# Half of the Gram products of the first layer become running sums on ScalarE, VectorE and GpSimd

**Profiler page.** How to read it: one execution, slowest core, us unless ns; L and a number is a source line. 1 busy time by engine, 2 the same in 40 slices (tenths; PEclk the granted TensorE clock), 3 DMA queues, 4 the chain that set the end, 5 groups by cost and what they waited for, 6 DMA issues and landing times. The chain is left out here.

```text
span 6691.1 us, 144257 instructions
## 1 busy us (share of the span) xinstructions
PE 5749.4 (86%) x51796; PEld 5262.7 (79%) x51796; DVE 4552.6 (68%) x5284; ACT 3640.7 (54%) x4872; POOL 4150.8 (62%) x3608
## 2 busy tenths in 40 slices
PE   6789999999999999999995368888888888888887
PEld 5678888888888888888884368788888888787887
DVE  6367777777777777777773786676776666666653
ACT  5555555555555555555541445555555555555554
POOL 0146666666666666666667687677776777676651
PEclk8899999999999999999998689999999999999999
DMA  5356676666766667666656469999999999999987
GB/s 129 125 156 207 201 219 200 206 201 206 214 204 202 200 204 214 204 202 201 198 169 174 130 170 252 251 261 262 263 266 256 255 266 258 255 259 252 262 246 216
DMA packets 1239334, 1441.35 MB, mean 215 GB/s; under 512 B 142960, under 2 KB 1025396, under 8 KB 1238516
## 3 DMA queue, kind: packets, MB, share of 16 engines
q1 hardware_dynamic: 1238516, 1431.07, 75.5%
HBM read 999.09 MB, written 431.64 MB: 214 GB/s over the span
## 5 line engine op out<-in xcount | busy, mean ns | idle before, releaser
L1257 PE MATMUL psC<-wide,xhl 128*128 128x256 bf16 x6144 | 1052.5, 282 | 57.9 <-DMA wide<-toeplitz_wide 40.7
L1254 PE MATMUL psC<-wide,xhl 128*128 128x192 bf16 x6144 | 873.3, 252 | 0.0
L1187 POOL TENSOR_TENSOR stage<-stage,nrow 128x1024 f32<-128x1024 f32 x240 | 612.0, 2550 | 387.5 <-DMA stage<-x_by_block_row 377.8
L1204 POOL COPY down<-xhl 48x448 f32<-48x448 f32 x512 | 516.0, 1008 | 491.7 <-PE psC L1263 387.5
L813 POOL TENSOR_TENSOR y<-y,grow 128x1024 f32<-128x1024 f32 x256 | 603.6, 2358 | 323.7 <-DVE y L657 323.7
L1348 ACT ACTIVATE xhl<-psC 128x512 f32<-128x512 f32 x512 | 303.6, 599 | 694.7 <-PE psC L1263 693.1
L824 POOL TENSOR_TENSOR q<-q,qinv 128x1024 f32<-128x1024 f32 x256 | 489.9, 1914 | 307.4 <-DVE qinv L731 307.4
L1263 PE MATMUL psC<-narrow,down 128*128 128x96 bf16 x6144 | 536.4, 212 | 164.6 <-POOL down L1207 95.2
L657 DVE TENSOR_TENSOR y<-psProj,rstd 128x1024 f32<-128x1024 f32 x256 | 313.6, 1225 | 515.6 <-POOL rstd L805 515.6
L1455 DVE SCALAR_TENSOR_TENSOR xhl<-xhl,psC 128x512 f32<-128x512 f32 x512 | 346.9, 680 | 465.9 <-ACT xhl L1348 465.7
L1254 PEld LDWEIGHTS psC<-wide,xhl 128*128 128x128 bf16 x6144 | 644.6, 116 | 17.6
(11 more groups left out here) (181 smaller groups left out, 14591.1 us busy)
## 6 DMA issues: line engine op xcount, KB each, us to landing
wide<-toeplitz_wide SPq DMA_DIRECT2D x1024, 140.0 KB, 5.9
xa<-in_x SPq DMA_DIRECT2D x256, 512.0 KB, 4.7
xb<-in_x SPq DMA_DIRECT2D x256, 512.0 KB, 3.8
xc<-in_x SPq DMA_DIRECT2D x256, 512.0 KB, 5.7
x_rows<-xc SPq DMA_DIRECT2D x256, 512.0 KB
res<-x_rows SPq DMA_DIRECT2D x256, 512.0 KB, 9.0
out<-res SPq DMA_DIRECT2D x256, 512.0 KB, 8.0
stage<-x_by_block_row SPq DMA_DIRECT2D x225, 512.0 KB, 9.0
```

Source lines behind the costliest of these rows:

```text
L1187: nc.gpsimd.tensor_tensor(v, v, nrow[:, 0:1, :].to_broadcast([P, NP_, C]), ALU.mult).then_inc(s_scaled, 1)
L1204: nc.gpsimd.tensor_copy(dst[lo, :, :, 0:last], src[lo, :, 0:NQ, CW:])
L1254: nc.tensor.matmul(dst[:, :, :, 2:], lhs, tab[:, :, 32 + part * 12:44 + part * 12], start=False, stop=False)
L1257: nc.tensor.matmul(dst, lhs, tab[:, :, part * 16:part * 16 + 16], start=(n == 0), stop=False)
```

**Timings so far.**

- median of 3 runs: 6668.7 us (6665.32 to 6675.22)
- profiled execution, its time: 6692.88 us
- its span: 6691.1 us
- PE (TensorE matmuls) busy: 5749.4 us (86%)
- DVE (VectorE) busy: 4552.6 us (68%)
- POOL (GpSimd) busy: 4150.8 us (62%)
- ACT (ScalarE) busy: 3640.7 us (54%)

**Task.**

```python
# x: (16, 128, 128, 128) float32
def _linear_attention(x, w_qkv, w_out, b_out, g_ln, b_ln):
    q, k, v = split(einsum('bxyc,cf->bxyf', x, w_qkv))       # 4 heads of 32
    q = softmax(q, axis=-2) * scale                          # over the 32 of a head
    k = softmax(k, axis=-1)                                  # over all positions of an image
    context = einsum('bhdn,bhen->bhde', k, v)
    out = einsum('bhde,bhdn->bhen', context, q)
    out = einsum('bxyf,fc->bxyc', out, w_out) + b_out
    return layer_norm(out) * g_ln + b_ln
def _gn(v, G=32, eps=1e-5):      # mean and variance over positions and 4 channels
    g = v.reshape(B_, H_, W_, G, C_ // G)
    m = mean(g, axis=(1, 2, 4)); s = var(g, axis=(1, 2, 4))
    return ((g - m) / sqrt(s + eps)).reshape(v.shape)
x = x + _linear_attention(_gn(x), ...)
x = x + _L1_conv_ref(_gn(x), ...)   # this _gn needs sum and sum of squares of each channel
```

**Patch.** Of the 8 tiles of 128 positions in a chunk, the first TG = 4 stay with the Gram matmul. For the other 4, GpSimd adds the chunk to a running array of sums (acc1), ScalarE squares it (sq), and VectorE adds the squares to a second running array (acc2). Once per image TensorE turns both arrays into columns by 4 + 4 matmuls with a column of ones. Beside that, ScalarE's square of x, which gives the first statistics, reads xT rather than PSUM and comes a step later; add_up moves from behind the sum of q to the start of the next step; the norm chain moves ahead of scale_rows; and several small operations of VectorE take another form (tensor_scalar for tensor_tensor and scalar_tensor_tensor).

```diff
@@ -255,6 +255,8 @@
     CHUNKS = IMGS * NCH
     W1 = C + 1
     BK = 96
+    TG = 4
+    TS = TPC - TG
     STORES = [16 * n for n in (4, 7, 4, 7)]
     with ExitStack() as ctx:
         sb = lambda n, s, d=F32: ctx.enter_context(nc.sbuf_tensor(n, s, d))
@@ -308,6 +310,9 @@
         norm_old = sb("norm_old", [P, 2])
         gram = sb("gram", [P, C])
         gsum = sb("gsum", [P, 2])
+        sq = sb("x1_squared", [P, TS, C])
+        acc1 = sb("x1_sum", [P, TS, C])
+        acc2 = sb("x1_square_sum", [P, TS, C])
         psR = [ps(f"psR{k}", [P, CT]) for k in range(2)]
         psO = ps("psProj", [P, CT])
         psC = ps("psCtx", [P, 512])
@@ -360,9 +365,15 @@
         s_y = sem("b_y")
         s_yg = sem("b_y_gained")
...
@@ -414,6 +425,8 @@
                         if not isinstance(img, int) or gc + 1 >= 4:
                             sp.wait_ge(s_store[k], img * (STORES[k] * NCH // 4) + (n + 1) // 4 * STORES[k])
                         sp.wait_ge(g_done, upto(gc - 2))
+                        sp.wait_ge(s_acc1, upto(gc - 2))
+                        sp.wait_ge(s_sq, upto(gc - 2))
                         sp.dma_start(xc[k][:, :, 0:C], x_chunk(img + (n + 1) // NCH, (n + 1) % NCH)
                                      ).then_inc(s_xc[k], 16)
                     if live(img, gc - 2):
@@ -465,10 +478,20 @@
                 if m == 0:
                     pe.wait_ge(g_taken, img)
                 v = xc[m % 4]
-                for t in range(TPC):
+                for t in range(TG):
                     mm = nc.tensor.matmul(psG[:, 0:W1], v[:, t, 0:C], v[:, t, :],
-                                          start=(m == 0 and t == 0), stop=(m == NCH - 1 and t == TPC - 1))
+                                          start=(m == 0 and t == 0), stop=False)
                 mm.then_inc(g_done, 1)
+
+            def turn_sums(img):
+                pe.wait_ge(s_acc1, img * NCH)
+                pe.wait_ge(s_acc2, img * NCH)
+                one = xc[0][:, 0, C:W1]
+                for t in range(TS):
+                    nc.tensor.matmul(psG[:, C:W1], acc1[:, t, :], one, start=False, stop=(t == TS - 1))
+                for t in range(TS):
+                    mm = nc.tensor.matmul(psG[:, W1:W1 + 1], acc2[:, t, :], one, start=(t == 0), stop=(t == TS - 1))
+                mm.then_inc(s_fin, 1)
 
             def turn_ek(n, ga, gb):
                 pe.wait_ge(k_exped, gb)
@@ -580,11 +603,17 @@
                                          ).then_inc(s_m, 1)
                     if live(img, ga):
                         turn_x(img, n, ga, gb)
+                    if n == 2 and image_live(img - 1):
+                        turn_sums(img)
 
             all_images(pe, image)
 
         @block.scalar
         def _(act):
+            def square(n, count):
+                act.wait_ge(t_taken, count)
+                return nc.scalar.activation(junk[:], xT[n][:], ACT.Square, accum_out=part_sums[:, 1, n:n + 1])
+
             def image(img, steps):
                 for n in range(steps):
                     ga, gb, gc = indices(img, n)
@@ -599,6 +628,12 @@
                         act.wait_ge(q_subbed, gb)
                         v = q[(n - 1) % 2]
                         nc.scalar.activation(v[:], v[:], ACT.Exp).then_inc(s_qexp, 1)
+                    if live(img, ga - 1) and n:
+                        square(n - 1, ga)
+                    if live(img, gc - 3):
+                        act.wait_ge(s_x1, gc - 2)
+                        act.wait_ge(s_acc2, upto(gc - 3))
+                        nc.scalar.activation(sq[:], xc[(n - 3) % 4][:, TG:, 0:C], ACT.Square).then_inc(s_sq, 1)
                     if live(img, gb):
                         act.wait_ge(s_nmax, gb + 1)
                         act.wait_ge(e_ready, upto(gb))
@@ -621,10 +656,10 @@
                         act.wait_ge(q_ready, upto(gb + 1))
                         if image_live(img + 1):
                             act.wait_ge(s_red, img + 2)
-                        src = psR[n % 2][:]
-                        nc.scalar.activation(junk[:], src, ACT.Square, accum_out=part_sums[:, 1, n:n + 1])
-                        nc.scalar.activation(xT[n][:], src, ACT.Identity, accum_out=part_sums[:, 0, n:n + 1]
+                        nc.scalar.activation(xT[n][:], psR[n % 2][:], ACT.Identity, accum_out=part_sums[:, 0, n:n + 1]
                                              ).then_inc(t_taken, 1)
+                        if n == NCH - 1:
+                            square(n, ga + 1).then_inc(s_sq0, 1)
 
             all_images(act, image)
 
@@ -657,8 +692,9 @@
                 nc.vector.tensor_tensor(y[:], psO[:].rearrange("p (t c) -> p t c", c=C), rs, ALU.mult
                                         ).then_inc(s_y, 1)
 
-            def reduce_sums(gb):
+            def reduce_sums(img, gb):
                 dve.wait_ge(t_taken, gb + NCH)
+                dve.wait_ge(s_sq0, img + 2)
                 nc.vector.tensor_reduce(sums1[:], part_sums[:], AX.X, ALU.add).then_inc(s_red, 1)
 
             def norm_weights(img, gb):
@@ -666,14 +702,14 @@
                 dve.wait_ge(s_stat, img + 2)
                 nc.vector.tensor_copy(stat[:], psC[:, 128:130]).then_inc(s_st, 1)
                 dve.wait_ge(s_st, base + 1)
-                nc.vector.tensor_tensor(var[:], stat[:, 0:1], stat[:, 0:1], ALU.mult).then_inc(s_st, 1)
+                nc.vector.tensor_scalar(var[:], stat[:, 0:1], stat[:, 0:1], -1.0, ALU.mult, ALU.mult).then_inc(s_st, 1)
                 dve.wait_ge(s_st, base + 2)
-                nc.vector.tensor_tensor(var[:], stat[:, 1:2], var[:], ALU.subtract).then_inc(s_st, 1)
+                nc.vector.tensor_scalar(var[:], var[:], stat[:, 1:2], None, ALU.add).then_inc(s_st, 1)
                 dve.wait_ge(s_st, base + 3)
                 nc.vector.tensor_scalar(var[:], var[:], 0.0, GN_EPS, ALU.max, ALU.add).then_inc(s_st, 1)
                 dve.wait_ge(s_pow, img + 2)
-                nc.vector.scalar_tensor_tensor(norm[:, 1:2], stat[:, 0:1], -1.0, norm[:, 0:1],
-                                               ALU.mult, ALU.mult).then_inc(s_st, 1)
+                nc.vector.tensor_scalar(norm[:, 1:2], stat[:, 0:1], norm[:, 0:1], -1.0, ALU.mult, ALU.mult
+                                        ).then_inc(s_st, 1)
                 dve.wait_ge(q_ready, gb)
                 nc.vector.tensor_scalar(wqk[:], wqkv[:, 0:2 * C], norm[:, 0:1], None, ALU.mult).then_inc(s_wk, 1)
                 dve.wait_ge(s_st, base + 5)
@@ -697,13 +733,12 @@
                 dve.wait_ge(s_split, base + 5)
                 nc.vector.tensor_copy(bk[low, 0, :], tq[low]).then_inc(s_wq, 1)
 
-            def add_up(n, gb):
-                m = (n - 1) % NCH
-                dve.wait_ge(ctx_done, gb)
-                dve.wait_ge(s_corr, gb)
-                dve.wait_ge(acc_done, upto(gb - 1))
-                nc.vector.scalar_tensor_tensor(ksum[:, m + 1:m + 2], ksum[:, m:m + 1], corr[:, m:m + 1],
-                                               ksum_c[:, m:m + 1], ALU.mult, ALU.add)
+            def add_up(m, count):
+                dve.wait_ge(ctx_done, count)
+                dve.wait_ge(s_corr, count)
+                dve.wait_ge(acc_done, upto(count - 1))
+                nc.vector.tensor_scalar(ksum[:, m + 1:m + 2], ksum[:, m:m + 1], corr[:, m:m + 1],
+                                        ksum_c[:, m:m + 1], ALU.mult, ALU.add)
                 nc.vector.scalar_tensor_tensor(acc[:], acc[:], corr[:, m:m + 1], psC[:, 0:C],
                                                ALU.mult, ALU.add).then_inc(acc_done, 1)
 
@@ -719,8 +754,8 @@
                                         ).then_inc(s_nmc, 1)
                 dve.wait_ge(s_nmc, gb + 1)
                 dve.wait_ge(s_nmax, gb)
-                nc.vector.tensor_tensor(nmax[:, n + 1:n + 2], nmax[:, n:n + 1], nmax_c[:, n:n + 1],
-                                        ALU.min).then_inc(s_nmax, 1)
+                nc.vector.tensor_scalar(nmax[:, n + 1:n + 2], nmax_c[:, n:n + 1], nmax[:, n:n + 1], None, ALU.min
+                                        ).then_inc(s_nmax, 1)
 
             def sum_q(n, gb):
                 m = (n - 1) % 2
@@ -740,13 +775,25 @@
                 mx = qmax[:, n % 2, :].unsqueeze(2).to_broadcast([P, TPC * HEADS, DH])
                 nc.vector.tensor_tensor(qv, v, mx, ALU.subtract).then_inc(q_subbed, 1)
 
+            def add_squares(img, n, gc):
+                dve.wait_ge(s_sq, gc - 2)
+                if (n - 4) % NCH == 0:
+                    if image_live(img - 1):
+                        dve.wait_ge(s_fin, img)
+                    nc.vector.tensor_copy(acc2[:], sq[:]).then_inc(s_acc2, 1)
+                else:
+                    dve.wait_ge(s_acc2, gc - 3)
+                    nc.vector.tensor_tensor(acc2[:], acc2[:], sq[:], ALU.add).then_inc(s_acc2, 1)
+
             def take_gram(img, gc):
-                dve.wait_ge(g_done, gc - 2)
+                dve.wait_ge(s_fin, img)
```

(46 more changed lines are left out.)

**Effect.** The kernel now needs 1.3% less time.

The changed kernel took 6588.3 us (median; 6558.5 to 6604.3) against 6671.4 us of the kernel before, a ratio of 0.9871 (95% interval 0.9832 to 0.9910). It is faster, by 83 us; forecast were 219 us.

The account below looks back on a forecast made before the run. TensorE was taken to bound the middle chunks, with GpSimd just under it after the change. Terms of -213 us (chunks), -22 us (image ends, net) and +19 us (last image) sum to -216 us: 6450 us, range 6395 to 6545 us.

Parts of the forecast that it names:

- room for the added work on every engine: Middle chunks: added about 1.2 us on GpSimd, 0.6 us each on VectorE and ScalarE; GpSimd stays just under TensorE's 11.3 us.
- The Gram matmuls that go are worth 0.9 us a chunk: Each chunk: half of the Gram matmuls' 1.79 us on TensorE goes, 0.9 us.
- 0.95 us with the shorter loop through VectorE: Each of 224 chunks of fourteen full images: 0.95 us off, as VectorE's loop loses two additions and ScalarE's square moves.
- The sum for GpSimd, 10.8 us: GpSimd per chunk: 8.2 us work, 1.34 us waiting for y and 1.2 us added make 10.8 us.
- GpSimd's own 1.2 us: GpSimd's added work per chunk, about 1.2 us, leaving 0.5 us to spare before GpSimd becomes the bound.
- The prediction's other way: GpSimd becomes the bound and waits stretch the chunk to 12.6 us: about 6740 us; chance of slower 0.08.
- Turning the sums gives back 2.5 us an image: Once per image: sixteen instructions that turn the sums, with VectorE's last addition ahead of them, cost 2.5 us.
- an image's end gains 4: Image's end: a scalar_tensor_tensor of 2.31 us becomes a tensor_scalar and VectorE's chain starts earlier, giving about 4 us.
- The last image grows by GpSimd's 1.2 us a chunk, 19 us: Last image: GpSimd alone sets the pace, so its added 1.2 us count in full 16 times, 19 us.
- The term of 213 us: Fourteen full images: 0.95 us off each of 224 chunks, 213 us in all.

**Why the prediction was wrong in size.**

**The main cause.** Halving the Gram took TensorE off the critical path before it had given what it could. The prediction took 0.95 us off each chunk because it found room for the added work on every engine; that step failed. With the new order alone a middle chunk takes 12.12 us and TensorE, idle for 0.01 us of it, bounds it; with the halved Gram it takes 11.56, and TensorE idles 0.31 us of it, nearly all of it behind GpSimd's product of q. Where this wait is absent (the second and the fourth chunk of an image) a chunk takes 11.22. What holds it at 11.56 is a loop over two chunks: GpSimd's product of q, TensorE's turning of q and all up to the projection, square, row sum, inverse deviation, y, GpSimd's gain and residual, product of q; 23.2 us in the trace. Three runs show that it is this loop, and not an engine's amount of work. With GpSimd's sum ahead of the product of q, and no work added, the middle chunk took 12.21 us, 0.65 more for a move of 1.19. With 1.0 us taken from the same sum where it stands, behind that product, it stayed at 11.56. With VectorE's sum of squares cut to one column, which took 0.41 us off GpSimd's power in the mean, it fell by 0.21, to 11.35. So of the 0.33 us that the loop adds (11.556 less 11.224), about two thirds come from that one addition.

**Point by point.** The prediction said:

1. *The Gram matmuls that go are worth 0.9 us a chunk, and 0.95 us with the shorter loop through VectorE.* TensorE's floor did fall by 0.9 us (12.12 to 11.22). The chunk got 0.62 of it against the kernel before, 12.18 to 11.56. The prediction had looked for the next bound by adding up each engine's work and waits. The sum for GpSimd, 10.8 us, came out as 11.3 (10.0 us busy and 1.3 us waiting for y, in a chunk of 11.56), 0.4 of the difference being the lengthened power; but a sum per engine can't see a loop that passes through four engines. Over the 192 middle chunks the loop costs 0.33 x 192 = 63 us. And the 0.95 us were taken off all sixteen chunks of an image, the first and the last too, where TensorE idles 1.2 and 6.5 us in the kernel after: there the halved Gram gave 0.0 and 0.25 us.

2. *GpSimd's own 1.2 us are what may tip the balance.* They cost nothing in the middle chunks: with the sum cut to one column the kernel took 6593.0 us, against 6588.3. The addition that costs is VectorE's 0.68 us, priced at nothing: cut to one column it left the kernel at 6517.3 us, 71 us less, of which the traces show 40 in the middle chunks, 18 in the third, 7 in the first and 8 in the last image. It starts together with GpSimd's power and holds it, 2.18 us in place of 1.64, inside the loop. Moved behind the subtraction on q, and so ahead of the row sum, it leaves the power alone but the row sum starts 0.47 us later in the mean, and the chunk gains only 0.04 us; so it is not the place beside the power alone that costs, but that the addition lengthens the loop in both places. Of the lock, the Trainium skill, "SBUF — State Buffer", section "Who interferes with whom", says that a VectorE instruction with two SBUF inputs contends with a GpSimd instruction that reads SBUF, and that the one issued first holds the other up. This trace agrees: 1.64 us of power becomes 2.18 beside the addition, and is 1.67 in the mean with the addition cut to one column. The prediction's other way, with GpSimd stretching the chunk to 12.6 us, didn't come about.

3. *Turning the sums gives back 2.5 us an image, and an image's end gains 4.* The turning costs more: with it left out the kernel took 6527.7 us, 61 us less, about 4 us an image. What the prediction left out is a stretch at a lower clock behind TensorE's wait: the granted clock of the third chunk is 0.89 in the mean, that of the second 1.00. In the mean of twelve images the third chunk takes 16.25 us where the second takes 11.22: 1.9 us are the matmuls that turn the arrays, 1.4 us the wait for VectorE's last addition, and about 1.6 us is what the Gram and two groups of transposes behind it take longer (the Gram 2.01 us in place of 0.89). GpSimd's 2.78 us of standing still costs nothing that the trace shows: TensorE doesn't wait for GpSimd in that chunk. The gain of the new order and forms was about sized right: alone they took 57 us off (6616.6 us), but in the traces only 24 us of it at the 15 ends; 27 us are in the first two chunks of the 16 images, for which the prediction gave no reason, so that the fit of the total is partly luck. It could have been more: the scalar_tensor_tensor of 2.3 us became a tensor_scalar of 0.21, but the cast and subtraction behind it now meet GpSimd's residual, at 1.03 and 1.39 us in the mean in place of 0.22 and 0.28.

4. *The last image grows by GpSimd's 1.2 us a chunk, 19 us.* It grew by 29 us, from 7.82 to 9.85 us a chunk, and another loop bounds it now: with GpSimd's sum cut to one column it still took 9.85 us. TensorE, with fewer matmuls in that stretch, has a granted clock of 0.62 in place of 0.87 (0.93 with the new order alone), and the projection takes 3.75 us in place of 2.02. It lies in the loop from y over projection, square, row sum and inverse deviation to the next y. VectorE's addition lengthens this loop as well, since GpSimd's first operation for the inverse deviation takes 0.58 us in place of 0.20 beside it; with the addition cut to one column most chunks took 9.48 us. The prediction's term isn't wrong in itself: beside its wait for y GpSimd idles only 0.34 us a chunk there, so that with the added work its own sequence needs 9.5 us.

**The sum.** By the traces the halved Gram and its arrays, set on the new order, give 102 us in the middle chunks and 12 in the first two, 3 at the image's ends, and cost 55 in the third chunks and 29 in the last image: 33 us net. With the 59 us of the new order that is 92 us within layer 0, where the prediction had 216. The term of 213 us came out as about 128 (these 117, and 11 that the new order gives in the middle chunks), which is most of the miss; the new order gave 50 us beside the middle chunks where 60 were forecast, the third chunks cost 55 in place of 37, and the last image 29 in place of 19. So about two thirds of the gain come from the part that the prediction gave 4 us an image, and one third from the part that it gave nearly all. That the arrays help at all rests on the traces (33 us) and on the medians (28 us), whose intervals overlap.

**What to carry to other kernels.**

When the bounding engine gets lighter, look for the next bound among the loops and not only among the engines: follow a wait back until it comes to the same instruction, count the chunks it spans, and divide. An operation placed behind the loop's last step on an engine is free, the same operation ahead of it costs its length over the number of chunks. Work added to an engine with room to spare can still lengthen an operation of another engine; place it where that operation is in no loop. Price once-per-image steps and stretches with little matmul work at the slower clock, since work taken from TensorE there can make the rest of its work slower.

**What the runs showed of the hardware that was not expected.**

- An addition of two SBUF operands on VectorE (0.68 us for 128x512) that starts together with GpSimd's power of 128x8 lengthens the power from 1.64 to 2.18 us; started 0.17 us ahead of GpSimd's addition of 128x8, it lengthens that from 0.20 to 0.58 us. When GpSimd is at work first, VectorE takes longer: 0.99 us for the same addition beside the end of GpSimd's product of q, and 2.04 us for a cast of 96x128 beside its residual, where the kernel before took 0.22.
- With eight in place of sixteen Gram matmul instructions a chunk in the last image, TensorE's granted clock was 0.62 in place of 0.87 (and of 0.93 with the new order and all sixteen), and sixteen instructions of the projection took 3.75 us in place of 2.02. With GpSimd's sum cut to one column the clock was 0.63, and with VectorE's 0.67.
- The wait of VectorE for GpSimd moved with the order of the small operations and did not vanish: 2.3 us at one scalar_tensor_tensor before, 2.0 us at a cast after.
